# Two-layer graph kernel: five semaphores in turn, sort keys transposed ahead of their payload, and 256 rows of a scatter written by SyncE

## What was changed

Three things are changed.

1. The pairs of semaphores that counted the landings of gathers and scatters by chunk (even, odd) become five in turn (`LANES`), and the same five serve both gather phases, another five both scatter phases.
2. In the sort, keys and payload get a semaphore each for their transposes. TensorE transposes the keys as soon as they are there, and the payload (into another PSUM bank) when its own step is done. The first step after a transpose reads one half of the keys straight from PSUM and copies the other half, where the whole was copied to SBUF before. Each step waits for the last key step, not for the payload.
3. POOL leaves out the last two columns of chunk 0 in the scatter of layer 0. SP writes them, row by row: for each of 128 partitions it loads two row numbers from SBUF into registers and issues two DMAs of one row (32 floats, 128 bytes) at those addresses. This stands in SP's program ahead of its wait for the end of the sort. POOL waits for these 256 DMAs too before it gathers.

```diff
+LANES = 5
+SP_COLS = 2
...
+def x_landed(n):
+    return GATHERED * (n // LANES + 1)
+
+def s_landed(k, chunks):
+    return GATHERED * chunks - (DMA * SP_COLS if k == 0 else 0)
...
+            for b in range(2):
+                sp.wait_ge(tile_out[b], DMA * len(TILES) // 2)
+            sp.wait_ge(dumps_in, DMA)
+            sp.wait_ge(rows_ready, 1)
+            for p in range(P):
+                _, at = nc.values_load_multi_w_load_instructions(
+                    idx_dst[p:p + 1, GROUP - SP_COLS:GROUP], engines=[mybir.EngineType.SP], min_val=0, max_val=2 * NODES + SLOTS - 1,
...
+                for k, row in enumerate(at):
+                    c = GROUP - SP_COLS + k
+                    sp.dma_start(halves1[bass.ds(row, 1)], rows[p:p + 1, c]).then_inc(singles_out, DMA)
+
             sp.wait_ge(sorting, SORT_STEPS)
             sorted_pairs(sorted_out, srcorder_in, key_ext[:], pay[:])
...
-                if n >= 2:
-                    pool.wait_ge(x_in[n % 2], GATHERED * (n // 2))
+                if n >= LANES:
+                    pool.wait_ge(gathered[n % LANES], x_landed(n - LANES))
...
-                if n >= 2:
-                    pool.wait_ge(rows_out[n % 2], GATHERED * (n // 2))
+                if n >= LANES:
+                    pool.wait_ge(scattered[n % LANES], s_landed(n % LANES, n // LANES))
...
-                for c in range(n * GROUP, (n + 1) * GROUP):
+                for c in range(n * GROUP, (n + 1) * GROUP - (SP_COLS if n == 0 else 0)):
                     pool.indirect_dma_start(halves1, bass.IndirectOffsetOnAxis(ap=idx_dst[:, c:c + 1], axis=0),
-                                            rows[:, c], None).then_inc(rows_out[n % 2], DMA)
-            for b in range(2):
-                pool.wait_ge(rows_out[b], GATHERED * CHUNKS // 2)
+                                            rows[:, c], None).then_inc(scattered[n % LANES], DMA)
+            for k in range(LANES):
+                pool.wait_ge(scattered[k], s_landed(k, lane_chunks(k)))
+            pool.wait_ge(singles_out, DMA * P * SP_COLS)
             pool.wait_ge(carry_out[0], DMA)
...
-                steps, half = SORT_TURNS[i]
-                pe.wait_ge(steps_done, steps)
-                for what, data in enumerate((skey, spay)):
+                key_steps, pay_steps, half = SORT_TURNS[i]
+                for steps, data, to, done in ((key_steps, skey, turned_keys, keys_done),
+                                              (pay_steps, spay, turned_pay, pay_done)):
+                    pe.wait_ge(steps_done, steps)
                     for k in range(2):
-                        turn = pe.transpose(psX[:, (2 * what + k) * P:(2 * what + k + 1) * P],
-                                            data[:, half, k * P:(k + 1) * P], ident[:])
-                turn.then_inc(turned, 1)
+                        turn = pe.transpose(to[:, k * P:(k + 1) * P], data[:, half, k * P:(k + 1) * P], ident[:])
+                    turn.then_inc(done, 1)
...
+                elif kind == "begin":
+                    ka, kb = halves(key, arg)
+                    if count:
+                        dve.wait_ge(keys_done, count)
+                        ka, turned_b = halves(turned_keys, arg)
+                        so.link(dve.tensor_copy(kb, turned_b))
                     else:
+                        dve.wait_ge(so.s, so.keyed)
+                    ko, kp = halves(skey[:, 1 - half], arg)
+                    so.do(TT(swaps[half].rearrange("p (m d) -> p m d", d=arg), ka, kb, ALU.is_gt))
+                    so.masked = so.n
+                    so.do(TT(ko, ka, kb, ALU.min))
+                    so.do(TT(kp, ka, kb, ALU.max))
+                    so.keyed = so.n
```

More of the change, by code:

```diff
@@ L64 @@
 ADDS = (HALF - 1) // UPPER
-TURN_SLOTS = 1
 EARLY_SLOTS = 14
@@ L76, in sort_plan, with end_compare @@
     col_bits = SORT_COLS.bit_length() - 1
-    plan, steps, half, turns, copies = [], 4, 0, [], []
+    stages = []
     for k in range(1, SORT_BITS + 1):
[L79 to L90, removed]
-        if k > col_bits:
[L93 to L98, removed]
+        stages.append(("flip", k))
+        if k > col_bits:
+            stages.append(("turn", None))
+            stages += [("compare", 1 << (j - col_bits)) for j in range(k - 1, col_bits - 1, -1)]
+            stages.append(("turn", None))
+        stages += [("compare", 1 << j) for j in range(min(k, col_bits) - 1, -1, -1)]
+    plan, turns, copies, steps, half, turned, open_compare = [], [], [], 4, 0, 0, None
+    pending = []
+    def end_compare():
+        nonlocal steps, open_compare
+        if open_compare is not None:
+            plan.append(("end", open_compare, 1 - half, len(copies)))
+            steps += 1
+            open_compare = None
+        for key_steps in pending:
+            turns.append((key_steps, steps, half))
+        pending.clear()
+    for kind, arg in stages:
+        if kind == "flip":
+            plan.append(("flip", arg, half, 0))
+            steps += len(flips_of(arg))
+        elif kind == "turn":
+            pending.append(steps)
+            turned += 1
+        else:
+            after_turn = bool(pending)
+            end_compare()
+            plan.append(("begin", arg, half, turned if after_turn else 0))
+            copies.append((steps, half, turned if after_turn else 0))
+            steps += 4 if after_turn else 3
+            half, open_compare = 1 - half, arg
+    end_compare()
     return plan, steps, half, turns, copies
@@ L117, with lane_chunks, l_landed @@
 SORT_PLAN, SORT_STEPS, SORT_END, SORT_TURNS, SORT_COPIES = sort_plan()
-def sort_slots():
[L124 to L140, removed]
-            slots.append([])
[L142 to L149, removed]
+def lane_chunks(k):
+    return len(range(k, CHUNKS, LANES))
+def x_landed(n):
+    return GATHERED * (n // LANES + 1)
+def s_landed(k, chunks):
+    return GATHERED * chunks - (DMA * SP_COLS if k == 0 else 0)
+def l_landed(n):
+    return GATHERED * lane_chunks(n % LANES) + 2 * GATHERED * (n // LANES + 1)
+def sort_slots():
+    slots, begun = [[]], []
+    for step in SORT_PLAN:
+        slots[-1].append(step)
+        if step[0] == "begin":
+            begun.append(len(slots) - 1)
+            slots.append([])
+    return slots, begun
+SORT_SLOTS, COMPARE_SLOTS = sort_slots()
+while SORT_SLOTS[EARLY_SLOTS][0][0] != "begin":
+    SORT_SLOTS[EARLY_SLOTS - 1].append(SORT_SLOTS[EARLY_SLOTS].pop(0))
+assert not any(step[0] == "begin" and step[3] for slot in SORT_SLOTS[:EARLY_SLOTS] for step in slot)
 def graph_layers(nc, x, src, dst, attr, ew, w1, b1, w2, b2, w, fcw, fcb, bias, eye, posn, flips, out):
@@ L338, in graph_layers @@
         psT, psX = psU[:, 0], psU[:, 1]
+        turned_keys, turned_pay = psX[:, 0:SORT_COLS], psR[:, 0, 0:SORT_COLS]
         upper = psX.rearrange("p (s k) -> p s k", s=UPPER)[:, :, 0:MUL * 3 * MUL].rearrange(
@@ L369, in graph_layers @@
         r_pay_copied, pay_copied = sem("r_pay_copied"), sem("pay_copied")
-        r_sort_turned, sort_turned = sem("r_sort_turned"), sem("sort_turned")
+        r_keys_turned, keys_turned = sem("r_keys_turned"), sem("keys_turned")
+        r_pay_turned, pay_turned = sem("r_pay_turned"), sem("pay_turned")
         r_sorting, r_built, r_stored, r_order_in, r_indexed, r_staged, r_unpacked = map(
@@ L383, in graph_layers @@
         pool_turn = sem("pool_turn")
-        x_in = [sem("x_in0"), sem("x_in1")]
+        gathered = [sem(f"gathered{k}") for k in range(LANES)]
         summed, meaned, centered, squared, stded, rstded, normed = map(
@@ L393, in graph_layers @@
         carry_out = [sem("carry_out0"), sem("carry_out1")]
+        singles_out = sem("singles_out")
         rows_ready = sem("rows_ready")
-        rows_out = [sem("rows_out0"), sem("rows_out1")]
+        scattered = [sem(f"scattered{k}") for k in range(LANES)]
         sorting, sorted_out, srcorder_in, idx_ready = map(
             sem, ("sorting", "sorted_out", "srcorder_in", "idx_ready"))
-        l_in = [sem("l_in0"), sem("l_in1")]
         l_summed, l_meaned, l_centered, l_squared, l_varsummed, l_stded, l_rstded, l_normed = map(
@@ L416, in graph_layers @@
                   "joint_mixed", "fixed"))
-        end_row_in, end_state_in, put_out = map(sem, ("end_row_in", "end_state_in", "put_out"))
+        end_row_in, end_state_in = map(sem, ("end_row_in", "end_state_in"))
         last_rows = (P - 1) * COLS
@@ L560, in _ @@
                         pair_store(m)
+            for b in range(2):
[5 more added lines that the diff above has]
+                    idx_dst[p:p + 1, GROUP - SP_COLS:GROUP], engines=[mybir.EngineType.SP], min_val=0, max_val=2 * NODES + SLOTS - 1,
+                    skip_runtime_bounds_check_because="the vector engine computes them from node numbers below NODES")
+                for k, row in enumerate(at):
+                    c = GROUP - SP_COLS + k
+                    sp.dma_start(halves1[bass.ds(row, 1)], rows[p:p + 1, c]).then_inc(singles_out, DMA)
```

(110 more changed lines are left out.)

## The program it belongs to

```python
edge_index = jnp.stack([src, dst])
h = jnp.maximum(_layernorm(x, axis=-1), 0.0)
x = x + _L0_gnn_ref(h, edge_weight, edge_attr_3, edge_index, w1, b1, w2, b2)
h = jnp.maximum(_layernorm(x, axis=-1), 0.0)
x = x + _L1_gnn_ref(h, edge_index, w, fc_w, fc_b, bias)
...
# _L0_gnn_ref
R = jax.nn.relu(abs_distances[:, None] @ w1 + b1) @ w2 + b2
Y = spherical_harmonics(rel_vec)
Fj = features[src]
# msg: for each edge, a sum over R * Y * Fj with constant coefficients, 32 values
out = out.at[dst].add(msg)
...
# _L1_gnn_ref
hp = jnp.einsum('nf,hfo->hno', h, w)
e = jax.nn.leaky_relu(a_src[:, src] + a_dst[:, dst] + fc_b[0], negative_slope=0.2)
# att: softmax of e over the edges with the same src
msg = att[:, :, None] * hp[:, dst, :]
agg = jax.vmap(lambda m: jax.ops.segment_sum(m, src, num_segments=n))(msg)
out = agg.mean(axis=0) + bias
```

## Where the time went without the edit

| | before |
|---|---|
| time, median of 3 (lowest to highest) | 1263.53 us (1263.34 to 1264.37) |
| the profiled execution's own time | 1266.9 us |
| span of the profiled execution | 1265.1 us |
| POOL busy | 947.2 us, 75% of the span |
| VectorE (DVE) busy | 830.3 us, 66% |
| TensorE (PE) busy | 535.3 us, 42% |
| ScalarE (ACT) busy | 413.2 us, 33% |
| scatters `halves<-rows,idx_dst` on POOL, x196 | 192.1 us busy, 980 ns each |
| chain that ended last | POOL 45%, issue 15% of the span |

### One profiled run, no edit

One profiled execution on the slowest core, in us unless ns is written; L12 is line 12 of the kernel. 1 busy time (PEld: TensorE's weight loads), 2 busy tenths in 40 slices (PEclk: granted clock), 3 DMA queues, 4 the chain that ended last, 5 costly groups with the idle time before them and its releaser, 6 DMA issues.

```text
span 1265.1 us, 10544 instructions
## 1 busy us (share of the span) xinstructions
PE 535.3 (42%) x2732; PEld 451.2 (36%) x2732; DVE 830.3 (66%) x1957; ACT 413.2 (33%) x1375; POOL 947.2 (75%) x994
## 2 busy tenths in 40 slices
PE   1699998999931110014334244444212422130000
PEld 0488886788820000014333234444212312130000
DVE  7889997999978887158987998856362433520000
ACT  3758775887323333012222222232021211200000
POOL 7777677777777777777777777777777777777767
PEclk9999999999965555555555555555555555555555
DMA  6999997210000001245555566421201102010000
GB/s 176 222 247 247 233 244 223 44 43 14 15 13 12 14 13 25 92 122 171 179 184 197 176 207 207 153 64 49 57 18 54 52 19 57 14 42 11 12 10 12
DMA packets 149477, 124.66 MB, mean 99 GB/s; under 512 B 119829, under 2 KB 130774, under 8 KB 143205
## 3 DMA queue, kind: packets, MB, share of 16 engines
q1 hardware_dynamic: 115540, 87.96, 23.4%
q0 software_dynamic: 31568, 22.28, 8.8%
q10 hardware_dynamic: 2304, 13.72, 2.7%
HBM read 65.38 MB, written 62.09 MB: 101 GB/s over the span
## 4 chain that ended last, share of the span: by engine, by line
POOL 45%; issue 15%; POOLq 0%
POOL arena L678 29%; POOL out_dram L686 15%; POOLq L154 0%; POOL halves L664 0%; POOL end_state L704 0%; POOL out_dram L708 0%; POOLq L683 0%; POOLq L696 0%
## 5 line engine op out<-in xcount | busy, mean ns | idle before, releaser
L664 POOL DMA_INDIRECT halves<-rows,idx_dst x196 | 192.1, 980 | 61.1 <-issue 61.1
L686 POOL DMA_INDIRECT out_dram<-rows,idx_out x196 | 191.1, 975 | 62.4 <-issue 62.4
L678 POOL DMA_INDIRECT arena<-halves,idx_src x196 | 185.6, 947 | 64.9 <-issue 64.9
L678 POOL DMA_INDIRECT arena<-halves,idx_dst_s x196 | 185.3, 945 | 59.7 <-issue 59.7
L606 POOL DMA_INDIRECT rows<-in_x_dram,idx_src x182 | 173.9, 956 | 59.9 <-issue 59.9
L932 PE MATMUL psM<-w2p,arena 65*128 65x384 f32 x392 | 172.7, 528 | 32.5 <-ACT arena L766 21.8
L943 PEld LDWEIGHTS psR<-prods,ident 128*128 128x128 f32 x896 | 124.9, 197 | 39.9 <-DVE prods L1265 3.4
L1023 PE MATMUL psR<-ident,hd 128*128 128x128 f32 x112 | 30.9, 432 | 227.2 <-DVE hd L1532 227.2
L1475 DVE TENSOR_REDUCE arena<-arena 128x896 f32<-128x1792 f32 x14 | 28.4, 2032 | 147.2 <-DMA arena<-halves,idx_dst_s 147.2
L943 PE MATMUL psR<-prods,ident 128*128 128x112 f32 x896 | 123.9, 278 | 1.6 <-DVE prods L1265 1.6
L1023 PEld LDWEIGHTS psR<-ident,hd 128*128 128x128 f32 x112 | 22.7, 240 | 228.7 <-DVE hd L1532 228.7
(11 more groups left out here) (232 smaller groups left out, 1491.6 us busy)
## 6 DMA issues: line engine op xcount, KB each, us to landing
halves<-paired SPq DMA_DIRECT2D x24, 1024.0 KB, 7.0
paired<-halves SPq DMA_DIRECT2D x24, 1024.0 KB, 7.8
states<-hd ACTq DMA_DIRECT2D x14, 952.0 KB, 4.0
paired<-in_x_dram SPq DMA_DIRECT2D x24, 512.0 KB, 4.3
out_dram<-prods SPq DMA_DIRECT2D x24, 512.0 KB, 3.1
arena<-dist_row SPq DMA_DIRECT2D x14, 448.0 KB
halves<-in_x_dram SPq DMA_DIRECT2D x1, 3152.0 KB, 14.8
halves<-rows,idx_dst POOLq DMA_INDIRECT x196
```

The costliest lines, as they stand in the source:

```text
L664: pool.indirect_dma_start(halves1, bass.IndirectOffsetOnAxis(ap=idx_dst[:, c:c + 1], axis=0), rows[:, c], None).then_inc(rows_out[n % 2], DMA)
L678: pool.indirect_dma_start(lring[:, b, k * GROUP + t], None, nodes1, bass.IndirectOffsetOnAxis(ap=idx[:, c:c + 1], axis=0)).then_inc(l_in[b ...
L686: pool.indirect_dma_start(out, bass.IndirectOffsetOnAxis(ap=idx_out[:, c:c + 1], axis=0), rows[:, c], None, bounds_check=bound, oob_is_err ...
```

## Forecast, written ahead of the run

POOL, issuing one indirect DMA after another, was taken to bound the kernel, so only DMAs it no longer issues save time: 1263.5 less 2.6 us for two scatters gives 1260.9 us, range 1259.6 to 1268.

## On the chip

Change in run time: -0.76%.

The changed kernel takes 1254.37 us (median of 4 runs, 1253.51 to 1254.44); the kernel before, 1263.43 us (median of 4, 1263.18 to 1264.37). The ratio is 0.9924, 95% interval 0.9912 to 0.9936: 9.1 us faster. The forecast was 1260.9 us, with a range from 1259.6 to 1268.

The account below looks back on a forecast made before the run.

Parts of the forecast that it names:

- next to nothing: POOL's waits in gathers and scatters: five semaphores drop some waits and add some, a few tenths of a us at most.
- the wait for the chunk before the last: POOL's semaphore wait: claimed long satisfied, with 14 scatters between, so five semaphores should bring next to nothing.
- a scatter's price: POOL's scatters of layer 0: (192.1 + 61.1) / 196 = 1.29 us each, busy and idle together.
- The faster sort brings nothing: Sort ahead of layer 1: indices already 5.3 us ahead of the first gather, so a faster sort only widens that lead.
- The two columns: POOL's scatters of layer 0: two of 196 leave POOL, saving 2.6 us, all of it usable.
- The cost on SyncE: SP's 128 rounds of row writes before its sort wait: 1.1 to 2.0 us a round, likely 1.5, so ready in time.
- the 504 us that the forecast asked for: SP must finish 128 rounds by 504.0 us, 1.77 us a round, to have the indices at 510.2.

## Looking back

### Why the prediction was wrong

The forecast was 1260.9 us, and 1254.37 was measured. (POOL is GpSimd, the engine that moves rows by index and sets the time.)

**The main cause of the gain is the change of semaphores, which the prediction put at next to nothing.** It said: the wait for the chunk before the last was long satisfied, so counting on five in place of two brings next to nothing. "Long" was too much, as in the scatters of before POOL's sequencer passed nearly all of these waits only 1.1 to 1.6 us after the last landing, some 12 DMAs before the first DMA behind them was recorded. But satisfied they were, and they were not the point: with five semaphores and the waits left two chunks back, the kernel took 1254.54 us, as the whole change. What mattered was stalls of 1.7 to 4.7 us of GpSimd's DMA issue, five in the trace of before, 12.0 us in all, in places where the program waits for nothing. With the pairs of semaphores put back into the changed kernel, four of them came back and it took 1260.97 us, 6.6 more. With the five semaphores alone in the kernel before, it took 1257.82 us, 5.5 less than the kernel before measured beside it, though it then waited for the sort. Why the issue stalls with two semaphores and not with three or five stays open.

**How that could have been read.** The prediction said that POOL issues one indirect DMA after another, and took a scatter's price as the mean of busy and idle time, so idle time that hangs on the semaphores stood at nothing in its sum. The mean of 196 hides a single stall. The list of POOL's waits in the kernel before has a column for the longest: 4.7, 1.7, 2.1 and 3.0 us, beside a usual 0.3, and the chain of waits named pieces of 2.06, 2.10 and 2.95 us in the middle of a phase. On the engine that sets the time, such a piece is the first thing to explain.

**"The faster sort brings nothing" failed too, as a consequence.** In the trace of before it was right: the indices were there 5.3 us before the first gather of layer 1. But POOL became some 8 us faster up to that point, and that used the lead up. With the sort of before put back into the changed kernel, POOL stood for 7.2 us waiting for the indices, and the kernel took 1258.72 us, 4.4 more than with the new sort. The new sort stores its pairs at 489.9 us in place of 501.3. A slack that is read from one trace holds only for changes smaller than itself.

**The two columns were sized nearly right.** Two of 196 scatters that POOL no longer issues were forecast at 2.6 us. With the semaphores of before, rows and sort together brought 1263.28 - 1260.97 = 2.3 us; in the changed kernel, leaving the rows on SyncE out cost 1.8 us, with intervals that overlap.

**The cost on SyncE was sized well.** A round loads two row numbers and issues two one-row DMAs; the forecast was likely 1.5 us a round, and at most 1.77 to be in time. The rounds ran from 279.5 us to 489.9: 210.4 / 128 = 1.64 us each, of which the register load took 0.75 and each one-row DMA 0.24. They ended 14 us ahead of the 504 us that the forecast asked for, though only as the new sort did (VectorE's last step ends at 489.8, and the pairs are stored at 489.9): a third column would end behind it, by an estimate from these rounds at 0.44 us a row (half of 1.64 - 0.75), 128 of them 57 us later.

**One cost was not foreseen.** With five semaphores the end of the kernel takes longer: from POOL's last DMA to the end of the span 6.2 us in place of 2.7, 4.8 of them after the last data had landed. With three semaphores in turn it took 3.9 us and the kernel 1251.2 us, the fastest of all that were run.

### What to carry to other kernels

- On the engine that sets the time, look at the longest wait of each group and not at the mean; a few waits of 2 to 5 us among hundreds of 0.3 us were worth more than two of 196 DMAs.
- Where GpSimd issues hundreds of indirect DMAs, the semaphore on which each counts can be a matter of time, not of order alone. In this kernel two in alternation or one for all stalled, three in turn did not and had the shortest end of those without stalls (five: 2.3 us longer).
- Parts of a change that seem worth nothing alone may be needed by another part. Here the faster sort is worth 4.4 us once POOL is faster; in the kernel before the indices were 5.3 us early, so it should bring nothing there (by the trace; the sort alone was not run). Measure such parts by taking each out of the whole.

### What the runs showed of the hardware

**GpSimd's DMA issue stalls by itself.** In nine stalls of two kernels (five in the kernel before, four in the changed one with the semaphores of before) it stood between two indirect DMAs with no wait of the program there, and went on 1.80 to 1.83 us after the newest recorded landing of the chunk before (or of the one semaphore for all). In the kernel before, this came at the 114th DMA of the gathers of `x`, of the scatters and of the gathers of layer 1, and in the last again at the 226th, 112 DMAs on (655.8 and 797.6 us). It is not the count alone: in the changed kernel with the semaphores of before, the 114th scatter is the fourth of its chunk and not the second, and there was no stall. None of the six kernels that turned through three or five semaphores had one.
**The end has a cost that grows with the semaphores.** After the last data had landed, GpSimd's closing step (a DRAIN in the trace) went on for 1.3 us with the pairs, 2.6 with three semaphores and 4.8 with five. The same number in all four kernels with five that were run as experiments (6.2 us behind the last DMA) says that it is no chance; what the step does in that time is open.

**GpSimd's sequencer runs ahead.** In the scatters of the kernel before it passed each wait but one with some 12 DMAs (15 us) ahead of that wait still to be recorded. So a wait can be less comfortably satisfied than the timeline of the DMAs suggests.

**A row written at an address from registers** cost SyncE 0.24 us for the DMA, the two numbers of a round 0.75 us for the load, and the whole round of two rows 1.64 us. For 128 rows, one column, that is 105 us of SyncE in place of 1.3 us of POOL.
